# Work around the last attention block of an attention and experts kernel is spread anew over units and engines

**Profiler page.** One profiled execution on the slowest core, in us unless ns is written; L12 is line 12 of the kernel. 1 busy time (PEld: TensorE's weight loads), 2 busy tenths in 40 slices (PEclk: granted clock), 3 DMA queues, 4 the chain that ended last, 5 costly groups with the idle time before them and its releaser, 6 DMA issues.

```text
span 309.8 us, 5195 instructions
## 1 busy us (share of the span) xinstructions
PE 277.6 (90%) x1667; PEld 251.8 (81%) x1667; DVE 219.9 (71%) x429; ACT 178.9 (58%) x320; POOL 111.9 (36%) x149
## 2 busy tenths in 40 slices
PE   7988999999999999999979959926986979989995
PEld 7657989999999999988968849815765868889984
DVE  4894989996889878974648994532465586356685
ACT  3972655655755656566656535613233445499982
POOL 3895998000002000000073347842035324357420
PEclk9997999999999999999999997968798899999999
DMA  6500020990000000000001402150001111214212
GB/s 209 201 2 0 1 72 0 268 284 2 0 2 0 3 0 0 2 1 0 2 15 53 123 35 99 36 161 14 19 17 55 34 52 36 63 51 111 62 29 90
DMA packets 18486, 17.09 MB, mean 55 GB/s; under 512 B 2410, under 2 KB 14940, under 8 KB 18460
## 3 DMA queue, kind: packets, MB, share of 16 engines
q1 hardware_dynamic: 17372, 15.31, 16.4%
q0 software_dynamic: 640, 1.31, 1.5%
q10 hardware_dynamic: 448, 0.14, 0.2%
HBM read 13.34 MB, written 3.42 MB: 54 GB/s over the span
## 4 chain that ended last, share of the span: by engine, by line
PE 70%; DVE 14%; issue 5%; POOL 4%; DMA 2%; ACT 2%; SPq 1%; POOLq 0%; DVEq 0%; ACTq 0%
PE ps L1229 7%; PE ps L1207 7%; PE ps L1230 7%; PE ps L1231 7%; PE ps L1208 7%; PE ps L1209 7%; PE ps L1143 6%; DVE pmax L821 4%; PE ps L1314 3%; PE ps L1302 2%; DVE ex_lo L985 2%; DMA raw<-in_ctx_dram 2%; PE ps L1377 2%; POOL norm L508 2%; PE ps L1339 2%
## 5 line engine op out<-in xcount | busy, mean ns | idle before, releaser
L746 ACT ACTIVATE ex_hi<-ps 128x768 fp32r<-128x768 f32 (+1 forms) x78 | 57.0, 730 | 77.3 <-PE ps L1209 77.2
L985 DVE TENSOR_TENSOR ex_lo<-ps,ex_hi 128x768 fp32r<-128x768 f32 (+1 forms) x78 | 66.4, 852 | 33.9 <-ACT ps L747 33.6
L821 DVE TENSOR_REDUCE pmax<-ps 128x1 f32<-128x512 f32 (+2 forms) x92 | 63.8, 732 | 7.1 <-PE ps L1143 6.1
L747 ACT ACTIVATE ps<-ps 128x768 f32<-128x768 f32 (+1 forms) x78 | 56.5, 724 | 0.0
L1207 PE MATMUL ps<-q_hi,ctxT_hi 97*128 97x384 f32 (+1 forms) x153 | 50.8, 332 | 4.5 <-DVE ex_lo L985 4.4
L1229 PE MATMUL ps<-ex_hi,ctx_both 128*97 128x384 f32 (+1 forms) x153 | 50.9, 333 | 0.0
L1230 PE MATMUL ps<-ex_hi,ctx_both 128*96 128x384 f32 (+1 forms) x153 | 49.7, 325 | 0.0
L1231 PE MATMUL ps<-ex_lo,ctx_both 128*97 128x384 f32 (+1 forms) x153 | 49.6, 324 | 0.0
L1208 PE MATMUL ps<-q_lo,ctxT_hi 96*128 96x384 f32 (+1 forms) x153 | 49.4, 323 | 0.0
L1209 PE MATMUL ps<-q_hi,ctxT_lo 96*128 96x384 f32 (+1 forms) x153 | 49.3, 322 | 0.0
L501 POOL TENSOR_TENSOR rstd<-veps,minus_half 128x3 f32<-128x3 f32 (+1 forms) x6 | 5.0, 829 | 110.8 <-DVE veps L808 110.8
(11 more groups left out here) (183 smaller groups left out, 520.1 us busy)
## 6 DMA issues: line engine op xcount, KB each, us to landing
raw<-in_ctx_dram SPq DMA_DIRECT2D x6, 384.0 KB, 6.2
w_raw<-in_L_ffn_W_dram SPq DMA_DIRECT2D x8, 256.0 KB, 3.6
raw<-in_L_ffn_W_dram SPq DMA_DIRECT2D x8, 256.0 KB, 5.7
raw<-in_L_ffn_b_dram SPq DMA_DIRECT2D x8, 256.0 KB, 3.4
shared<-routing SPq DMA_DIRECT2D x8, 192.0 KB, 3.2
x_slots<-shared SPq DMA_DIRECT2D x1, 1088.0 KB, 6.8
shared<-x_slots SPq DMA_DIRECT2D x17, 64.0 KB, 1.9
y_slots<-shared SPq DMA_DIRECT2D x17, 64.0 KB, 1.5
```

Of the source, the lines that this page charges most:

```text
L746: nc.scalar.activation(ex_pair(ex_hi, u % P_RING, js, n), scores, ACT.Exp)
L747: nc.scalar.activation(scores, scores, ACT.Exp).then_inc(ex_ready, 1)
L821: nc.vector.tensor_reduce(pmax[:, FIRST_TILE[b] + t, place:place + 1], max_home(s)[:, 0:w], AX.X, ALU.max).then_inc(max_reduced, 1)
L985: nc.vector.tensor_tensor(ex_pair(ex_lo, u % P_RING, js, n), whole, ex_pair(ex_hi, u % P_RING, js, n).bitcast(F32), ALU.subtract).then_inc ...
```

**Starting point.**

- time, median of 3 runs: 311.64 us (311.54 to 312.67)
- the profiled execution: 311.56 us, span 309.8 us
- mean granted TensorE clock: 0.967 of full speed
- TensorE matmul busy: 277.6 us (90%)
- VectorE busy: 219.9 us (71%)
- ScalarE busy: 178.9 us (58%)
- GpSimd busy: 111.9 us (36%)
- chain that ended last, by engine: PE 70%, DVE 14%, issue 5%, POOL 4%, DMA 2%, ACT 2%

**Computes.**

```python
x = x + jnp.tanh(g_xattn[0]) * xattn(layernorm(x), ctx_768, Wq, bq, Wk, bk, Wv, bv)   # x [1, 1024, 128], ctx_768 [1, 6404, 96]
x = x + jnp.tanh(g_ffn[0]) * ffn(layernorm(x), W1, b1, W2, b2, Wr, br)

# xattn: query = x Wq + bq, key = ctx Wk + bk, value = ctx Wv + bv; softmax(query key^T / sqrt(128)) value
# ffn, 8 experts, W1 [8, 128, 512], W2 [8, 512, 128], top 2:
logits = jnp.einsum('bsd,de->bse', input_emb, Wr) + br
route_w = jax.nn.softmax(logits, axis=-1)
_, topk_idx = jax.lax.top_k(route_w, TOP_K)
mask = jax.nn.one_hot(topk_idx, E, dtype=route_w.dtype).sum(-2)
routed = route_w * mask
routed = routed / routed.sum(axis=-1, keepdims=True)
h = jax.nn.relu(jnp.einsum('bsd,edh->ebsh', input_emb, W1) + b1[:, None, None, :])
expert_out = jnp.einsum('ebsh,ehd->ebsd', h, W2) + b2[:, None, None, :]
return jnp.einsum('bse,ebsd->bsd', routed, expert_out)
```

**Change tried.**

- The steps for placing rows move to other units: choose from 10 to 11, the experts' first tiles stay at 13 (a step of their own, `firsts`), slots stays at 14, the columns of each slot tile (`tiles`) move behind it to 15, pick from 13 to 17, share to 18, gains to 19.
- ScalarE rounds the weights (a copy to the high half, two per expert, on units of their own) instead of VectorE; it also normalises the rows after attention in place of GpSimd, as `Identity(rstd * x + lean)`, with lean = -mean * rstd from VectorE.
- GpSimd makes the low halves of experts 0 to 3 alone, three of them before it scatters rows and the fourth behind; VectorE makes those of experts 4 to 7.
- Slot tiles are loaded back to 13 places in SBUF instead of 3; SyncE issues all loads ahead of the stores instead of a store between two loads. The first slot tile is turned at unit 24 instead of 23.
- The loads of column numbers into registers have no bounds check; VectorE's and TensorE's first ones stand earlier.

```diff
@@ -55,22 +55,28 @@

 POST_FIRST = dict(u_copy=3, project=5, gate=5, residual=6, stats=7, turn=12, logits=14, shift=15, compare=16, exp=17,
                   rank=18, weights=20, pick=21, share=23)
-POST_PLACED = dict(u_copy=2, project=3, gate=3, residual=4, stats=4, turn=7, logits=8, shift=8, compare=9, exp=9,
-                   rank=10, choose=10, weights=11, count=12, offsets=12, pick=13, tiles=13, slots=14, share=15, gains=16)
-POST_LAST = dict(u_copy=1, project=2, gate=2, residual=3, stats=3, turn=6, split=6, logits=7, shift=7, compare=8, exp=8,
-                 rank=9, weights=10, pick=10, share=11, turn_r=12, copy_r=12)
+POST_PLACED = dict(u_copy=2, project=3, gate=3, residual=3, stats=4, lean=5, normalize=6, turn=7, logits=8, shift=8,
+                   compare=9, exp=9, rank=10, choose=11, weights=11, count=12, offsets=12, firsts=13, slots=14, tiles=15,
+                   pick=17, share=18, gains=19)
+POST_LAST = dict(u_copy=1, project=2, gate=2, residual=2, stats=3, lean=4, normalize=5, turn=7, split=7, logits=8, shift=8,
+                 compare=9, exp=9, rank=10, weights=11, pick=11, share=12, turn_r=13, copy_r=13)
 POST = [POST_FIRST, POST_PLACED, POST_LAST]
 TOP = 2
 LOAD_GROUP = 4
-PLACE_BEHIND = 4
-STORE_LAG = 6
-FIRST_SLOTS = [23, 25]
+PLACE_BEHIND = 3
+POOL_SPLITS = 4
+ROUND_1 = [4, 6, 9, 11, 12, 15, 17, 20]
+SPLIT_1 = {4: 16, 5: 16, 6: 18, 7: 21}
+SPLIT_2 = {4: 17, 5: 19, 6: 22, 7: 24}
+FIRST_SLOTS = [24, 25]
 GATHER_UNIT = 22


 def load_columns(nc, engine, row, last):

-    return list(nc.values_load_multi_w_load_instructions(row, engines=[engine], min_val=0, max_val=last)[1])
+    return list(nc.values_load_multi_w_load_instructions(
+        row, engines=[engine], min_val=0, max_val=last,
+        skip_runtime_bounds_check_because="the row is a count of experts held to E - 1, times a constant")[1])


 def attention_experts(nc, x, ctx, g_xattn, g_ffn, wq, bq, wk, bk, wv, bv, w1, b1, w2, b2, wr, br, out):
...
         y_r = shared[:, SPAN:3 * SPAN].rearrange("p (k n) -> p k n", k=2)
         r_b = shared[:, 3 * SPAN:5 * SPAN].rearrange("p (k n) -> p k n", k=2)
         bias_2 = shared[:, 0:E * P]
-        X_RING, Y_RING = 3, 3
-        xs = shared[:, 5 * SPAN:5 * SPAN + X_RING * P].rearrange("p (r n) -> p r n", n=P)
-        ys = shared[:, 5 * SPAN + X_RING * P:5 * SPAN + (X_RING + 2 * Y_RING) * P].rearrange("p (r k n) -> p r k n", k=2, n=P)
-        assert 5 * SPAN + (X_RING + 2 * Y_RING) * P <= 6 * BANK
+        X_SPARE, Y_RING = 3, 3
+        x_spare = shared[:, 5 * SPAN:5 * SPAN + X_SPARE * P].rearrange("p (r n) -> p r n", n=P)
+        ys = shared[:, 5 * SPAN + X_SPARE * P:5 * SPAN + (X_SPARE + 2 * Y_RING) * P].rearrange("p (r k n) -> p r k n", k=2, n=P)
+        assert 5 * SPAN + (X_SPARE + 2 * Y_RING) * P <= 6 * BANK
+
+        XS = ([x_spare[:, r, :] for r in range(X_SPARE)] + [norm[:, t, :] for t in range(PLACED)]
+              + [xT[:, t * P:(t + 1) * P] for t in range(PLACED)])
...


             for pair in range(E // 2):
-                sync.wait_ge(w_lo_ready, W_RING + pair + 1)
+                split = W_RING + pair
+                if split < POOL_SPLITS:
+                    sync.wait_ge(w_lo_ready, split + 1)
+                else:
+                    sync.wait_ge(w1_lo_split, split - POOL_SPLITS + 1)
+                    sync.wait_ge(w2_lo_split, split - POOL_SPLITS + 1)
                 for e in range(2 * pair, 2 * pair + 2):
                     row = b1[e:e + 1, :].partition_broadcast(P).rearrange("p a n -> p (a n)")
                     sync.dma_start(bias_1[:, e * H:(e + 1) * H], row).then_inc(bias_1_in, 16)
@@ -455,18 +472,17 @@
                     sync.wait_ge(rows_placed, 16 * TOP * PLACED)
                 if j >= X_RING:
                     sync.wait_ge(xs_turned, j - X_RING + 1)
-                sync.dma_start(xs[:, j % X_RING, :], x_slots[j * P:(j + 1) * P, :]).then_inc(xs_in[j % X_RING], 16)
+                sync.dma_start(XS[j % X_RING], x_slots[j * P:(j + 1) * P, :]).then_inc(xs_in[j % X_RING], 16)

             def store_slots(j):
                 sync.wait_ge(ys_summed, j + 1)
                 sync.dma_start(y_slots[j * P:(j + 1) * P, :], ys[:, j % Y_RING, 0, :]).then_inc(ys_stored[j % Y_RING], 16)

-            for j in range(SLOT_TILES + STORE_LAG):
-                if j < SLOT_TILES:
-                    load_slots(j)
-                if j >= STORE_LAG:
-                    store_slots(j - STORE_LAG)
-                if j == SLOT_TILES + STORE_LAG - 3:
+            for j in range(SLOT_TILES):
+                load_slots(j)
+            for j in range(SLOT_TILES):
+                store_slots(j)
+                if j == SLOT_TILES - 4:
                     fetch_routing(0)
                     fetch_routing(1)
             for e in range(2, E):
@@ -574,15 +590,16 @@
             nc.gpsimd.tensor_copy(full[:, :], full_i[:, :])
             nc.gpsimd.tensor_copy(nth[:, :], nth_i[:, :]).then_inc(tables_ready, 1)
             pool.wait_ge(ctxT_lo_ready, NW)
-            nc.gpsimd.memset(xs[:, 0, :], 0.0).then_inc(slots_zeroed, 1)
-            for b in range(NB - 1):
-                inverse_deviation(NB + b)
-                normalize(NB + b)
+            nc.gpsimd.memset(x_spare[:, 0, :], 0.0).then_inc(slots_zeroed, 1)
+            inverse_deviation(NB)
+            normalize(NB)
+            inverse_deviation(NB + 1)

             def split_weights(e):
-                pool.wait_ge(w_hi_ready, e + 1)
+                pool.wait_ge(w1_hi_ready, e + 1)
                 nc.gpsimd.tensor_tensor(w1_lo[:, e * H:(e + 1) * H], weights_slot(e)[:, 0, :],
                                         w1_hi[:, e * H:(e + 1) * H].bitcast(F32), ALU.subtract)
+                pool.wait_ge(w2_hi_ready, e + 1)
                 nc.gpsimd.tensor_tensor(w2_lo[:, e, :, :].rearrange("p c d -> p (c d)"),
                                         weights_slot(e)[:, 1, :],
                                         w2_hi[:, e, :, :].rearrange("p c d -> p (c d)").bitcast(F32),
...
             pool.wait_ge(norm_ready, 2 * NB - 2)
             for t in range(PLACED):
                 place_rows(t)
-            for e in range(PLACE_BEHIND, E):
+            for e in range(PLACE_BEHIND, POOL_SPLITS):
                 split_weights(e)

             pool.wait_ge(columns_ready, 1)
@@ -618,7 +635,6 @@
             columns = []
             sum_slots(0)
             inverse_deviation(2 * NB - 1)
-            normalize(2 * NB - 1)
             for j in range(1, SLOT_TILES):
                 sum_slots(j)

                 if step_at(b, i, "u_copy"):
                     act.wait_ge(ex_used, (b + 1) * UNITS)
                     nc.scalar.copy(u_sb[:, 0:n], UB[b % 2][0:CA, 0:n]).then_inc(u_copied, 1)
+                if step_at(b, i, "normalize"):
+                    act.wait_ge(lean_ready, b)
+                    for t in range(FIRST_TILE[b], FIRST_TILE[b] + BLOCK_TILES[b]):
+                        last = nc.scalar.activation(norm[:, t, :], tok[:, t, :], ACT.Identity, bias=lean[:, t:t + 1],
+                                                    scale=rstd[:, 1, t:t + 1])
+                    last.then_inc(norm_ready, 1)
                 if step_at(b, i, "turn"):
                     act.wait_ge(x_turned, NB + b + 1)
                     if b == NB - 1:
...
                     nc.scalar.copy(rT[:, :], UB[b % 2][0:E, 0:n]).then_inc(r_copied, 1)
                     act.wait_ge(r_copied, 1)
                     act.dma_start(r_dram[:, :], rT[:, :]).then_inc(r_stored, 16)
+
+            def round_first(e):
+                act.wait_ge(scores_ready, (NB - 1) * UNITS + ((e + 1) * HC - 1) // 2 + 1)
+                act.wait_ge(w_in[e % W_SLOTS], 32 * (e // W_SLOTS + 1))
+                nc.scalar.copy(w1_hi[:, e * H:(e + 1) * H], weights_slot(e)[:, 0, :]).then_inc(w1_hi_ready, 1)
+
+            def round_second(e):
+                act.wait_ge(ex_used, (NB - 1) * UNITS + split_unit(e) + 1)
+                nc.scalar.copy(w2_hi[:, e, :, :].rearrange("p c d -> p (c d)"), weights_slot(e)[:, 1, :]).then_inc(w2_hi_ready, 1)

             def round_slots(j):
                 act.wait_ge(xs_turned, j + 1)
                     else:
                         beside_first_block(i)
                     if b == NB - 1:
+                        for e in range(E):
+                            if i == ROUND_1[e]:
+                                round_first(e)
+                            if i == split_unit(e) + LAG + 1:
+                                round_second(e)
                         for j, unit in enumerate(FIRST_SLOTS):
                             if i == unit:
                                 round_slots(j)
...
                     step(last)
                 if step_at(b, i, "stats"):
                     statistics(1, b)
+                if step_at(b, i, "lean"):
+                    dve.wait_ge(rstd_ready, NB + b + 1)
```

(88 more changed lines are left out.)

**Effect.** New time over old: 0.9456, so faster.

With the change the kernel takes 295.09 us (294.78 to 295.19), against 311.9 us beside it: a ratio of 0.9456 with an interval of 0.9436 to 0.9477, so 16.8 us or 5.4% less.

A forecast was written before the change was run, and what follows sets the result against it. TensorE was taken to bound the third block and the slot tiles. From 311.6 us, 15.3 us of stops and 2 us of slow clock come off and 0.7 us for ScalarE is added: 295 us, range 288 to 303.

The forecast's parts named there:

- The block's waits: Third block: 4 of TensorE's 5.9 us of waits for VectorE's low halves and GpSimd's normalisation come back.
- The first slot tile: TensorE's wait for the first slot tile: 4 of 6.49 us come back, as the scatter starts some 5 us earlier.
- GpSimd's last split: TensorE's wait for GpSimd's last weight split: all 3.25 us come back.
- Among the slot tiles: TensorE's stops behind GpSimd's normalisation and SyncE's stores, which hold up slot and register loads: 4 of 4.24 us come back.
- The clock: Half clock after TensorE's stops: two stretches cost 1.3 us each, of which 2 us are counted as coming back.
- ScalarE: Sixteen roundings and six normalisations moved onto ScalarE may give 0.7 us back as a loss.
- the way to a slower time: In every unit, ScalarE's sixteen roundings each cost near 0.6 us, first slot tile no earlier: 314 us, chance of slower 0.02.

**Why the prediction was right in its sum and wrong in most of its terms.**

The forecast was 295 us (288 to 303) and the kernel took 295.09. It expected TensorE's stops in the third block and among the slot tiles to go, 15.3 us of them, with 2 us of the time that TensorE loses at the lower clock behind stops, and 0.7 us lost to ScalarE. The measured fall has the same size and another make-up.

**The main cause.** TensorE stood still 10.6 us less (1.5 us in the third block, 0.6 at the first slot tile, 3.25 at GpSimd's last weight split, 5.2 among the slot tiles), and with these stops went 5.3 us of slow clock behind them. By stage, 9.0 us left the 17 slot tiles (46.6 to 37.6 us) and 7.9 the attention ahead of them (189.5 to 181.6 us).

Among the slot tiles undoing parts of the change shows the cause. With three places for slot tiles, a store between two loads and the normalisation on GpSimd all put back, the stage took 5.3 us longer; with the bounds checks of the register loads put back, 3.4 us longer. The two must not be added up to 8.7 of the 9.0: 0.9 us of them is slow clock left over from the first slot tile's stop, no run undid both, and 1.7 of the 9.0 us is the slow clock behind the stop of 3.25 us, which stayed away in both runs. Ahead of the slot tiles the rounding of the weights matters most: back on VectorE it made the attention 6.1 us longer, and the kernel took 299.87 us. It did so by other waits than those that had gone (the stop of 3.25 us stayed away), so the 6.1 us price the rounding's place in the changed kernel and are not a share of the 7.9. The largest stop that went there, 3.25 us with 1.7 us of slow clock behind it, went by the order of the work; that is read from the timelines and was not undone by itself.

**The block's waits: predicted 4 us back, measured 1.5.** The prediction said VectorE would be relieved by losing its roundings and by spread placing steps. The first half is right and the second is wrong: with the steps back at their old units the attention was as short (181.2 against 181.6 us). TensorE's waits in the block fell from 6.1 to 4.6 us only. That the rounding is the half that counts is shown for the block as a whole, not for the 4.4 us of stops for low halves: with it back on VectorE these were 0.3 us, and the wait for the chosen rows 3.3 us. The choice of placed rows, made one unit later just ahead of the matmul that needs it, gave a wait of 2.1 us that was 0.2 before and is 0.6 us with the old units. Another 1.5 us come from the new split on VectorE, held up by GpSimd (below).

**The first slot tile: predicted 4 us back, measured 0.6.** The scatter did start earlier as forecast: 38.2 us behind the block's first scores instead of 42.9 (181.12 - 142.89 against 184.84 - 141.95). The slot load was issued 4.4 us earlier, counted the same way (57.1 us instead of 61.5). Two things that the term left out took most of it back. TensorE came to the wait 1.9 us earlier. And the load issued at 199.96 us landed 5.9 us later, where the one issued at 203.40 us had taken 4.1: six bias loads of 256 KB stand right ahead of it (four before), and the DMA engines were 94% busy from 200 to 205 us. These bias loads wait for GpSimd's weight split behind the scatter. With the rounding on VectorE the scatter ended later and the wait was 8.2 us; with all splits on GpSimd the scatter was shorter but the splits behind it ended later, and the wait was 7.7 us.

**GpSimd's last split: predicted 3.25 us back, and all of it came.** The reason is the order, not VectorE's share of the splits: with all eight splits on GpSimd the stop stays away and the time is 295.1 us. Nor is it the engine that rounds: with the roundings on VectorE, at the changed kernel's units, the stop stays away too. Before, VectorE rounded the last expert only at unit 24, behind TensorE's stop at unit 23 (its rounding ended at 214.7 us, the split at 217.3 us). Now the first slot tile is turned a unit later and the last rounding falls inside the stop (201.47 us). That the turn's new unit does it is read from the timelines; no run moved it alone.

**Among the slot tiles: predicted 4 us of stops back, measured 5.2, in a stage 9.0 us shorter.** The mechanism was named rightly (GpSimd's normalisation and the stores in SyncE's list hold up the slot loads, the register loads stop the engines) and its size was too small. The stops that ended were 5.2 us, not 4: a third one, of 1.3 us on TensorE's own register loads, was not in the sum. It ends at 254.09 us. The bounds checks had no term of their own; put back, they cost 3.4 us. Beside the 5.2 us of stops, 3.4 of the 9.0 us are clock, half of it behind the stop for GpSimd's last split, and 0.4 is not assigned.

Repairing either the places or the normalisation is nearly enough: three places with a store between two loads cost 1.1 us, GpSimd's normalisation alone nothing among the slot tiles, both together 5.3 us. Two repairs of one chain (normalisation, sum, store, load) mask each other when they are undone one at a time. The checks mask in the other direction: taken out of the kernel before they gave 1.9 us of the slot tiles, and 1.7 us of time, because TensorE then waited longer for the late load (2.9 instead of 2.1 us).

**The clock: predicted 2 us back, measured about 5.3.** The slow clock cost 6.9 us before and 1.6 us after. The prediction counted two of four places, at 1.3 us each from stretches of 5 us, less something; each of the four cost 1.7 or 1.8 us. Not every stop is followed by one: behind the wait of 2.1 us for the chosen rows the clock stayed full in the changed kernel and fell to 0.50 in two of the other runs, with the same wait ahead.

**ScalarE: predicted 0.7 us lost, nothing found.** Its sixteen roundings take 0.60 us each and stand in the idle time behind its exponentials. That it would hold up each unit was the way to a slower time, and it did not happen: the only wait of TensorE on ScalarE in the block is 1.0 us for the normalisation, where the wait on GpSimd's had been 1.5.

So the stops gave 10.6 us where 15.3 were forecast, and the clock 5.3 where 2 were. The terms for the block and the first slot tile were too large by 5.9 us, those for the slot tiles and the clock too small by 4.5, and the errors nearly met: that the sum came out at 295 is luck, and only the term for GpSimd's split has both its size and its stop right. About 0.9 us of the 16.8 are assigned to no term.

**What to carry to other kernels.**

Price a stop of TensorE with the slow clock behind it, and price register loads with checks on every engine that does them. Where a load stands behind a store in one queue, look for what makes the store late, and undo causes in pairs before calling one of them worthless. A wait for a chain that starts earlier shrinks only by how much its end gains on the engine that waits: here a scatter that started 4.7 us earlier took 0.6 us off the wait.

**What the runs showed of the hardware.**

VectorE and GpSimd hold each other up. VectorE's split of a half expert takes 0.68 us and took 3.39 us while GpSimd ran its own two (timeline after):

```profile
194.35 3.39 DVE L1003 TENSOR_TENSOR ctxT_lo<-w_raw,ctxT_hi 128x512 fp32r<-128x512 f32 x1
194.65 1.29 POOL L600 TENSOR_TENSOR ctxT_lo<-raw,ctxT_hi 128x512 fp32r<-128x512 f32 x1
195.90 1.28 POOL L603 TENSOR_TENSOR ctx_both<-raw,ctx_both 128x512 fp32r<-128x512 f32 x1
...
198.53 0.68 DVE L1008 TENSOR_TENSOR ctx_both<-w_raw,ctx_both 128x512 fp32r<-128x512 f32 x1
```

The low half that TensorE waits for stands behind it, which gave the stop of 1.5 us; without splits on VectorE that stop was gone. The Trainium skill, SBUF — State Buffer, section "SBUF: two separate sides", calls the port pair that the two engines share an exclusive lock: of a GpSimd operation and a VectorE operation with two SBUF inputs (against a GpSimd operation that reads SBUF) the one that starts first has it, and the other fully blocks. By that rule the trace agrees: the split lasted 3.39 us against 0.68 and ended 0.56 us after GpSimd's second.

It goes the other way as well: the ten scatter issues of GpSimd took 12.6 us with no splits on VectorE, 13.5 us with six of VectorE's eight beside them, and 14.9 us with six splits and six roundings. Roundings alone did not do it: in the kernel before four of them ran beside the scatter, and it took 12.65 us. The same section says that a VectorE copy of float32 within SBUF locks GpSimd out, so that it cannot write the descriptors of its DMAs. The 12.65 us show no such delay for these copies of 0.42 to 0.53 us, and the 14.9 us cannot tell the copies from the splits beside them.
